# First attention: the difference of neighbouring slopes made on GpSimd, VectorE's steps behind the routing reordered

### Which function is being tuned?

```python
logits = jnp.einsum('bhqd,bhkd->bhqk', Q, K) / jnp.sqrt(d)
gates = jax.nn.sigmoid(logits)
pos = jnp.flip(jnp.cumsum(jnp.flip(gates, axis=-1), axis=-1), axis=-1)
pos = jnp.minimum(pos, npos_max - 1)
pos_ceil, pos_floor = jnp.ceil(pos).astype(jnp.int32), jnp.floor(pos).astype(jnp.int32)
logits_int = jnp.einsum('bhqd,dn->bhqn', Q, pos_emb)
logits_ceil = jnp.take_along_axis(logits_int, pos_ceil, axis=-1)
logits_floor = jnp.take_along_axis(logits_int, pos_floor, axis=-1)
w = pos - pos_floor
scores = jax.nn.softmax(logits + logits_ceil * w + logits_floor * (1.0 - w), axis=-1)
out = jnp.einsum('bhqk,bhkd->bhqd', scores, V)
```

### What was edited?

GpSimd computes the difference of neighbouring slopes once the sixth predicated copy of the tile has ended. VectorE now does, behind the sixth copy, the slope product, the division of the tile before, the first floor step (r2) of the next tile, and then the product with the floor, which waits for GpSimd. The maximum, with the next tokens' normalisation, moves from behind the first predicated copy to behind the second. The counts of the semaphore `front` are renumbered, and two semaphores are new.

```diff
+                def changes(k, p):
...
+                    pool.wait_ge(front, FRONT * k + SHIFTS[BITS - 1])
+                    if follows(l, k):
+                        pool.wait_ge(tt_mm[QUADS - 1], k)
+                    pool.tensor_tensor(heads(terms)[:, :, 1:SEG], heads(xr[p])[:, :, 0:S], heads(xr[p])[:, :, 1:SEG],
+                                       ALU.subtract).then_inc(change_ready, 1)
...
                     def body(k, p):
+                        changes(k, p)
                         bias_x(k)
                         spread_v(k + 1, 1 - p)
...
-                def floors(k, p):
+                def halves(k, p):
 
                     dve.wait_ge(pos_ready, QUADS * (k + 1))
-                    V.tensor_scalar(r2, pos[p], 2.0 * (NPOS - 1), -0.5, ALU.min, ALU.add).then_inc(front, 1)
-                    at(k, R2)
+                    V.tensor_scalar(r2, pos[p], 2.0 * (NPOS - 1), -0.5, ALU.min, ALU.add).then_inc(r2_ready, 1)
+
+                def floors(k):
+
+                    dve.wait_ge(r2_ready, k + 1)
                     V.tensor_tensor(t16, iota, r2, ALU.subtract).then_inc(front, 1)
+                    if follows(l, k):
+                        at(k - 1, TERMS)
                     V.tensor_scalar(fl, r2.bitcast(U16), 1, None, ALU.logical_shift_right).then_inc(front, 1)
...
                         shift(p, i)
-                        if i == 0:
+                        if i == 1:
                             between()
...
                     change = heads(terms)[:, :, 1:SEG]
-                    if follows(l, k):
-                        dve.wait_ge(tt_mm[QUADS - 1], k)
-                    V.tensor_tensor(change, heads(xr[p])[:, :, 0:S], heads(xr[p])[:, :, 1:SEG], ALU.subtract)\
-                        .then_inc(front, 1)
-                    at(k, CHANGE)
+                    dve.wait_ge(change_ready, k + 1)
                     V.tensor_tensor(change, change, heads(fl)[:, :, 1:SEG], ALU.mult).then_inc(front, 1)
...
                         if not last:
-                            floors(k, p)
+                            floors(k)
                             route_slopes(k, p, between)
                         else:
                             between()
+                        if not last:
+                            slope_terms(k, p)
                         if not first:
                             divide(k - 1)
+                        if next:
+                            halves(k + 1, 1 - p)
                         if not last:
-                            slope_terms(k, p)
                             base_terms(k, p)
                         if not first:
                             residual(k - 1)
```

More of the change, by code:

```diff
@@ L39 @@
 CAPACITY = int(B * S * 1.25 / 8)
[L42 to L46, removed]
+T16, FLOOR = 1, 2
+MASKS = [3, 4, 6]
+SHIFTS = [5, 7, 8, 9, 10, 11]
+SLOPED, TERMS = 12, 13
+FRONT = 13
 BACK = 1
@@ L239, in bass_decoder_stack @@
         front = sem("front")
+        r2_ready = sem("r2_ready")
+        change_ready = sem("change_ready")
         back = sem("back")
@@ L446, in hide_row, with heads @@
                     pool.tensor_copy(hideb[:], hide[l][:, bass.ds(k, 1), :].rearrange("p a s -> p (a s)")).then_inc(hideb_ready, 1)
+                def changes(k, p):
+                    def heads(ap):
+                        return ap.rearrange("p (h i) -> p h i", h=H)
+                    pool.wait_ge(front, FRONT * k + SHIFTS[BITS - 1])
[3 more added lines that the diff above has]
+                                       ALU.subtract).then_inc(change_ready, 1)
                 if l == 0:
@@ L458, in attention @@
                         body(2 * pair + 2, 0)
+                    changes(B - 1, 1)
                     bias_x(B - 1)
@@ L1483, in attention, with body @@
                     tokens(1)
-                    def body(k, p, first=False, more=True, last=False):
+                    halves(0, 0)
+                    def body(k, p, first=False, more=True, last=False, next=True):
                         def between():
@@ L1512, in attention @@
                     body(B - 2, 0, more=False)
-                    body(B - 1, 1, more=False)
-                    body(B, 0, more=False, last=True)
+                    body(B - 1, 1, more=False, next=False)
+                    body(B, 0, more=False, last=True, next=False)
                 elif l in MASKED:
```

### Where does the old version spend its time?

The page is one execution under the profiler, slowest core; times in us unless marked ns, Lnnn a source line. Parts: engine busy times, 40 slices in busy tenths (PEclk is TensorE's granted clock), DMA queues, the critical chain, the costliest instruction groups (busy, mean ns, idle before and its releaser), DMA issues. The chain is left out here.

```text
span 3032.3 us, 67869 instructions
## 1 busy us (share of the span) xinstructions
PE 2532.5 (84%) x22988; PEld 1946.9 (64%) x22988; DVE 2112.1 (70%) x3999; ACT 1605.4 (53%) x4063; POOL 351.5 (12%) x812
## 2 busy tenths in 40 slices
PE   2788878787878748997999997999857777799998
PEld 1555656565556545665999995666425556699997
DVE  4999999999999867887111115888778887533333
ACT  2566666666666416775344433777117775344443
POOL 0000000000000001112000000111015554000000
PEclk9898989898888869997999998999779998899999
DMA  2000000000000000000000000000000000000001
GB/s 86 2 3 2 3 2 3 2 3 2 3 2 2 1 0 9 9 9 17 8 14 7 14 0 5 9 8 8 0 6 14 16 14 14 4 10 10 10 10 31
DMA packets 41609, 28.04 MB, mean 9 GB/s; under 512 B 8528, under 2 KB 37712, under 8 KB 41424
## 3 DMA queue, kind: packets, MB, share of 16 engines
q1 hardware_dynamic: 41552, 27.29, 3.1%
HBM read 25.18 MB, written 2.10 MB: 9 GB/s over the span
## 5 line engine op out<-in xcount | busy, mean ns | idle before, releaser
L1074 ACT ACTIVATE attention_space<-pb,nmax 128x128 f32<-128x128 f32 x2048 | 570.7, 413 | 187.5 <-DVE nmax L1408 127.0
L1742 DVE SCALAR_TENSOR_TENSOR X<-pb,expert_space,X 128x128 f32<-128x128 f32 x768 | 216.2, 344 | 586.3 <-PE pb L940 585.7
L1249 ACT ACTIVATE expert_space<-pb,expert_space 128x512 f32<-128x512 f32 x512 | 323.8, 687 | 469.9 <-PE pb L929 443.1
L634 PE MATMUL pb<-cst,attention_space 128*128 128x128 f32 x2048 | 372.6, 312 | 170.8 <-ACT attention_space L1074 166.6
L940 PEld LDWEIGHTS pb<-expert_space 128*128 128x128 f32 x4096 | 484.6, 192 | 32.9 <-DVE X L1742 18.6
L940 PE MATMUL pb<-expert_space 128*128 128x128 f32 x4096 | 486.2, 276 | 18.9 <-ACT expert_space L1249 18.9
L1353 DVE COPY_PREDICATED attention_space<-attention_space 128x1552 f32<-128x1552 uint8 (+2 forms) x192 | 447.8, 2332 | 7.5 <-DVE attention_space L1344 1.7
L634 PEld LDWEIGHTS pb<-cst,attention_space 128*128 128x128 f32 x2048 | 251.1, 156 | 258.9 <-ACT attention_space L1074 234.3
L929 PE MATMUL pb<-XTs,w1s 128*128 128x512 f32 x1536 | 396.7, 403 | 1.0 <-POOL w1s L488 1.0
L929 PEld LDWEIGHTS pb<-XTs,w1s 128*128 128x128 f32 x1536 | 278.4, 190 | 52.8 <-issue 1.9
L1408 DVE TENSOR_REDUCE nmax<-pb 128x4 f32<-128x512 f32 x384 | 238.5, 684 | 73.1 <-PE pb L675 68.1
(11 more groups left out here) (223 smaller groups left out, 3764.9 us busy)
## 6 DMA issues: line engine op xcount, KB each, us to landing
ctxb<-ctx_t SPq DMA_DIRECT2D x128, 64.0 KB, 1.7
expert_space<-f_w SPq DMA_DIRECT2D x16, 256.0 KB, 2.8
expert_space<-f_w SPq DMA_DIRECT2D x32, 128.0 KB, 2.1
ctxv<-ctx_t SPq DMA_DIRECT2D x32, 64.0 KB, 1.7
out<-X SPq DMA_DIRECT2D x1, 2048.0 KB, 8.7
wat<-attn_w SPq DMA_DIRECT2D x1, 1024.0 KB
attention_space<-iota_in SPq DMA_DIRECT2D x1, 516.0 KB
wf<-f_w SPq DMA_DIRECT2D x1, 512.0 KB
```

Of the source, the lines that this page charges most:

```text
L634: t = nc.tensor.transpose(pbank[4 + r % 2][:, j * S:(j + 1) * S], prob[:, QH * r + j, :], ident)
L1074: e = nc.scalar.activation(prob[:, h, :], src, ACT.Exp, bias=nmax[:, h:h + 1])
L1249: nc.scalar.activation(hT[g % 2][:, c, :], pbank[(g * nch + c) % H_BANKS][:, :], ACT.Gelu, bias=b1b[p][:, c:c + 1]).then_inc(e_gelu, 1)
L1742: a = V.scalar_tensor_tensor(X[:, b, :], pbank[4 + g % Y_BANKS][:, t * D:(t + 1) * D], WGT[:, bass.ds(2 * pair + (b * n + p), 1)], X[:, b, ...
```

### How fast was the old version?

| what | value |
|---|---|
| time, median of 3 runs (lowest, highest) | 3032.38 us (3031.14, 3034.41) |
| the profiled execution: time, span | 3034.4 us, 3032.3 us |
| VectorE busy, first 950 us | 878.31 us |
| TensorE matmul busy, first 950 us | 728.44 us |
| ScalarE busy, first 950 us | 567.49 us |
| GpSimd busy, first 950 us | 50.47 us |
| granted TensorE clock, first 950 us | 0.89 |

### What did the forecast say?

VectorE's in-order wait for positions was to close a loop: 16.6, 2.3, 9.5 and 3.1 make 31.5 us per tile, 0.8 more. Some 29 tiles add 23 us, end tiles return about 5: 3050 us, range 3037 to 3072.

### Did it help?

The edit cost 0.85% of the run time.

| | before | after |
|---|---|---|
| time, median | 3032.90 us (4 runs) | 3056.95 us (4 runs, 3055.68 to 3064.80) |
| ratio, 95% interval | | 1.0085 (1.0067 to 1.0103) |
| span of the profiled execution | 3032.3 us | 3055.3 us |
| end of the first attention (start of the next layer norm's last step) | 1073.62 us | 1092.44 us |
| mean tile, start of one maximum to the next, 29 tiles | 30.76 us | 31.41 us |

The kernel became slower by 24 us, though VectorE has 75 us less to do. The first attention starts at the same time in both (50.94 and 50.99 us), so of the 23 us between the two profiled executions 18.8 lie in this stage, 29 tiles times 0.65 us. The rest, some 4 us, lies in later stages whose code is unchanged: the first feed-forward took 67.4 us in place of 65.4, the last attention's 312.8 in place of 309.8, and the others differ by -1.9 to +1.5 us.

What follows compares the result with a forecast made beforehand.

Steps and rivals of the forecast that it cites:

- GpSimd would not bind: GpSimd's subtraction per tile, estimated at 5.1 us, was to be done before the floor product could start.
- the nearly two microseconds argued: Room for GpSimd's subtraction: estimated at 5.1 us, it would add time only if contention with VectorE stretched it beyond 7 us.
- The 5 us that the first and last tiles were to give back: First attention's first and last tiles lack the wait for positions; they were to return about 5 of 23 us lost.
- The sum: New loop per tile: 16.6, 2.3, 9.5 and about 3.1 us, together 31.5 us, 0.8 us more than before.
- 14.9 us: Positions to next maximum's end: floor product 2.3, then 9.5 to that end, plus about 3.1 for third mask and second copy.
- a fixed 16.6: Maximum's end to ScalarE's last copy of the positions, through exponentials, turned scores and gates: 16.6 us in each tile.
- the opening one: First attention before the change: VectorE, busy nearly all the time, sets the 30.67 us tile; 2.28 us less leaves about 28.4.
- the other side: Faster: if a shorter path or cheaper second copy lets VectorE's 28.4 us set the tile, 2960 us; chance of faster 0.14.

### Why was the prediction right, and where it was not?

It forecast 3050 us, slower, within 3037 to 3072; the kernel went from 3032.9 to 3056.95 us, slower by 0.67 to 1.03%.

The main cause is the one it gave: the next tile's first floor step now stands ahead of the floor product, so VectorE, in order, waits there for positions that themselves follow from its last maximum. The wait is 3.4 us per tile (95.5 us over 28), against 2.28 us of work taken off. That it is not GpSimd is shown by putting the subtraction back on VectorE ahead of that wait: 3055.99 us, the same. That it is the order is shown by putting the first floor step alone back behind the residual: the first attention took 1024.78 us, against 1041.45 in the changed kernel and 1022.68 before. That it is this wait's loop is shown by taking 0.35 us of unrelated work out of it: 3034.8 us, the time of before. What the third part of the change, the maximum's later place, costs alone is not shown: with the maximum put back GpSimd came late and the time was 3074.49 us.

The forecast said that GpSimd would not bind, with an estimate of 5.1 us for the subtraction. It took 4.89 us on average, and wherever VectorE waits for positions it ended ahead of them, so this held there. But the margin was not the nearly two microseconds argued. The forecast let the subtraction run beside the floor step; with the maximum moved back that step took 3.39 us in place of 1.24 because GpSimd was still at work, so GpSimd must end before the positions come, and it did so by 0.37 us in one of the tiles shown. The Trainium skill, "SBUF — State Buffer", section "Who interferes with whom", says that of VectorE and GpSimd the one that starts second on the port pair they share is blocked until the first is done, and counts among those that contend VectorE operations with two inputs from SBUF and `tensor_scalar` in a two-port mode. The traces agree on both sides: the floor step, a `tensor_scalar`, ended 1.09 us after GpSimd, and GpSimd took 5.66 us begun beside the slope product and 3.60 us begun after it. In which mode the floor step ran no row shows.

The 5 us that the first and last tiles were to give back did not come: the stage's 18.8 us are all of 29 times 0.65. In the first tile the floor step took 4.63 us, again until 1.09 us after GpSimd's end (91.82 to 92.91), and in the last the product waited 2.30 us for GpSimd. So where no positions are waited for, GpSimd did bind.

The sum was 31.5 us per tile and the mean measured is 31.41, but that is luck in part: two of its terms were off in opposite ways. From the positions to the end of the next maximum the forecast had 14.9 us; it is 14.42 (531.23 to 545.65). From the maximum to the positions it had a fixed 16.6; it ran from 16.43 to 18.08, 17.0 on average. The plain loop is thus 16.43 and 14.42, 30.85 us, only 0.1 us more than the tile of before. With it alone the 29 tiles would have lost some 3 us, not 19. The other 0.56 us per tile come, by the rows, with TensorE's clock: in a row of five tiles the stretch at 1.2 GHz lasted 10.2 us in place of 6.8 in the first two, and the clock was back at 2.4 GHz 11.7 and 10.0 us after the maximum; there the path took 18.1 and 17.3 us. In the other three the clock was back after 8.9, 8.6 and 8.4 us, and the path took 16.7, 16.5 and 16.4. No run holds the clock up through the path, so its share is read from these rows and not shown by a change. A fixed sum could not have foreseen that taking out 0.35 us would win back 0.7 us per tile (31.41 to 30.71), as it did.

The step that failed is the opening one, that VectorE alone sets the pace, and with it the price of the other side: that VectorE's own work would leave 28.4 us per tile and 2960 us if the wait didn't bind. With the subtraction left out altogether the old kernel took 3034.3 us against 3035.0, and VectorE waited 2.4 us per tile for TensorE's running sum. VectorE was busy 92% of the first 950 us, and yet not alone in setting the tile: the way from a maximum over ScalarE and TensorE to the next maximum was just as long. The trace of before held it: TensorE's running sum ended at 533.53 us, and VectorE's maximum began at 533.63. And of the 24 us measured some 4 lie in later stages, which the forecast did not touch and nothing here explains.

### What carries over to other kernels?

A busy engine's work is worth its time only if no loop through other engines is as long: follow the chain from one product of a tile round to the same product of the next, over every engine, before pricing a saving; leaving the work out on the chip, output aside, settles it in one run. In an engine that runs in order, a step of the next tile put ahead of a product that others wait for ties the two tiles together, and a few tenths of a microsecond in such a loop can decide over the whole loss: here 0.35 us per tile, over 32 tiles 11 us, took some 20 us off the time. A loop that contains TensorE's pauses isn't a fixed sum, so look at the spread of its tiles, not at their mean.

### What did the runs show of the hardware?

The tile came to 30.72 us in four kernels in which VectorE waited at different places or hardly at all: the old one with all its work, the old one without the subtraction (2.4 us for TensorE), the one with the floor step back (2.3 us for GpSimd), and the one with the statistics moved (2.76 us for the positions). In the last, the loop by its shortest path would be 16.43 and 14.08, 30.5 us; the path was 16.64 in its place. In these kernels the granted clock fell once per tile, 30.7 us apart and for 6.8 us, some 0.8 us after the end of TensorE's pause once they had settled. In the changed kernel, whose loop is 30.85 us, the falls came 30.7 us apart four times out of five and 34.1 us the fifth, which is again 157.0 us for five tiles, and the low stretch was either 6.8 or 10.2 us. The Trainium skill, "TensorE: Matmul & The Clock Gate", section "HAM oscillation — how this bites in real kernels", tells of a kernel whose TensorE falls back to half clock in the wait of every tile and starts each one cold; the trace agrees in that the work after each pause of 3.6 to 3.9 us begins, within about a microsecond, at 0.50.

Why a loop slightly under 30.72 us settles exactly there, and one slightly over it does not, was not isolated by a run, but the rows allow a reading. The path grows the later the clock is back. To keep in step with falls 30.72 us apart, the kernel with the statistics moved needs a path of 30.72 less 14.08, 16.64 us, and that is what it took, with the clock back 8.9 us after the maximum. The changed kernel would need 30.72 less 14.42, 16.30 us, shorter than any path seen there (16.42), so it slides against the falls until a long stretch comes. Why the falls stand 30.72 us apart is not shown.
